# Running norm, router and shared expert of a tile inside the next tile's scan, in a selective-scan and expert kernel

**Profile.** One profiled execution on the slowest core, in us unless ns is written; L12 is line 12 of the kernel. 1 busy time (PEld: TensorE's weight loads), 2 busy tenths in 40 slices (PEclk: granted clock), 3 DMA queues, 4 the chain that ended last, 5 costly groups with the idle time before them and its releaser, 6 DMA issues.

```text
span 2011.1 us, 23869 instructions
## 1 busy us (share of the span) xinstructions
PE 1577.8 (78%) x6593; PEld 917.2 (46%) x6594; DVE 1156.2 (57%) x1828; ACT 946.7 (47%) x1769; POOL 1093.9 (54%) x511
## 2 busy tenths in 40 slices
PE   7486887868778677786664987997399999999990
PEld 2121221312223122221113655665399999999980
DVE  3298898888988889888892322432122222222226
ACT  3676676666776666765531322331133333333333
POOL 0598888998989989889871444344011111111114
PEclk9698987979989799897796989999699999999995
DMA  4643426444254443544415200010455555555537
GB/s 121 146 103 98 105 59 141 106 99 110 59 131 106 100 110 70 130 96 107 110 35 192 71 32 21 21 42 22 142 183 180 183 183 183 183 183 180 179 116 253
DMA packets 135129, 235.70 MB, mean 117 GB/s; under 512 B 29248, under 2 KB 66608, under 8 KB 134944
## 3 DMA queue, kind: packets, MB, share of 16 engines
q1 hardware_dynamic: 126544, 217.28, 39.3%
q0 software_dynamic: 8528, 17.77, 2.6%
HBM read 193.76 MB, written 41.24 MB: 117 GB/s over the span
## 4 chain that ended last, share of the span: by engine, by line
PE 41%; POOL 26%; DVE 11%; issue 9%; ACT 6%; another core or an unknown queue 4%; DMA 2%; SPq 1%; ACTq 0%; POOLq 0%; DVEq 0%
POOL X L425 15%; PE psH L1471 13%; PE psP L1482 12%; POOL X L438 5%; DVE psH L1011 4%; PE psP L1393 3%; PE psH L1402 3%; PE psP L1355 3%; DVE X L1022 2%; POOL ud L410 2%; POOL spe L407 2%; POOL spr L408 2%; POOL ud L413 1%; DVE X L1011 1%
## 5 line engine op out<-in xcount | busy, mean ns | idle before, releaser
L425 POOL TENSOR_TENSOR X<-rep,B 128x2048 f32<-128x2048 f32 x128 | 576.9, 4526 | 98.8 <-DMA rep<-ud_dram 64.7
L1344 PE MATMUL psA<-X,gsum 128*32 128x512 f32 x1024 | 338.2, 657 | 207.4 <-DVE X L1022 190.6
L828 ACT ACTIVATE psH<-rep,A_q 128x512 f32<-128x512 f32 x512 | 350.1, 689 | 169.9 <-DVE X L1022 157.9
L501 POOL DMA_INDIRECT con_dram<-eo,dest x71 | 68.0, 957 | 488.5 <-ACT eo L922 488.5
L1011 DVE TENSOR_TENSOR_SCAN psH<-psH,X 128x512 f32<-128x512 f32 x192 | 233.2, 1220 | 87.3 <-POOL X L425 81.4
L1471 PEld LDWEIGHTS psH<-nTb,ew_s 128*128 128x128 f32 x2272 | 267.0, 193 | 3.6
L1471 PE MATMUL psH<-nTb,ew_s 128*128 128x128 f32 x2272 | 267.2, 276 | 0.0
L1344 PEld LDWEIGHTS psA<-X,gsum 128*32 128x32 f32 x1024 | 45.8, 112 | 485.0 <-DVE X L1022 409.9
L1011 DVE TENSOR_TENSOR_SCAN psH<-psH,carry,X 128x512 f32<-128x512 f32 x192 | 244.2, 1280 | 32.8 <-POOL X L425 30.9
L1022 DVE TENSOR_TENSOR X<-psH,C 128x512 f32<-128x512 f32 x384 | 258.4, 673 | 0.0
L1482 PE MATMUL psP<-ew_s,hT 128*128 x1136 | 257.0, 379 | 0.7 <-DVE eb L1220 0.7
(11 more groups left out here) (170 smaller groups left out, 1826.0 us busy)
## 6 DMA issues: line engine op xcount, KB each, us to landing
ew_s<-in_L_ffn_ew_dram SPq DMA_DIRECT2D x79, 1024.0 KB, 5.0
rep<-ud_dram SPq DMA_DIRECT2D x128, 512.0 KB, 8.7
ud_dram<-ud SPq DMA_DIRECT2D x32, 512.0 KB, 2.6
xb<-rows_dram SPq DMA_DIRECT2D x71, 128.0 KB, 4.0
B<-bc_dram SPq DMA_DIRECT2D x128, 64.0 KB, 6.3
C<-bc_dram SPq DMA_DIRECT2D x128, 64.0 KB, 7.2
con<-con_dram SPq DMA_DIRECT2D x16, 512.0 KB, 8.8
out_dram<-xall SPq DMA_DIRECT2D x8, 512.0 KB, 2.9
```

The costliest lines, as they stand in the source:

```text
L425: nc.gpsimd.tensor_tensor(X[:, Q % NX], rep[:, g % 2, 1], B4[:, f:f + 1, :].broadcast_to([P, NR, TC]), ALU.mult).then_inc(bx_ready, 1)
L828: nc.scalar.activation(psH[:, r, :], rep[:, g % 2, 0, r, :], ACT.Exp, scale=A_q[:, c, r, f:f + 1]).then_inc(dA_ready, 1)
L1344: ins = nc.tensor.matmul(psA[r * GJ:(r + 1) * GJ, g % 2, :], gsum[:], X[:, Q % NX, r, :], start=False, stop=(f == NF - 1), skip_group_chec ...
```

**Timings so far.**

| what | value |
|---|---|
| time, median of 3 runs | 2022.22 us (2021.38 to 2024.87) |
| time of the profiled execution | 2013.44 us |
| its span in the trace | 2011.1 us |
| busy in the span: TensorE, VectorE, GpSimd, ScalarE | 1577.8, 1156.2, 1093.9, 946.7 us |
| mean granted TensorE clock | 0.892 |

**Computes.**

```python
# x: (4, 1024, 256); all float32
h = x * rsqrt(mean(x*x) + 1e-5) * norm_scale              # then h @ w_in, w_in: (256, 1024)
xs, res = split(h @ w_in); res = silu(res)                # 512 channels each
xs = silu(causal_depthwise_conv(xs, conv_w) + conv_b)     # 4 taps
delta, B, C = split(xs @ w_xproj)                         # 16, 16, 16
delta = softplus(delta @ w_dt + b_dt)
ys = scan over time of  s = exp(delta*A)*s + (delta*xs)*B # 16 states a channel
x = layernorm(x + x + ((sum_n ys*C + xs*D) * res) @ w_out)

normed = x * rsqrt(mean(x*x) + 1e-8) * norm_weight
shared = relu(normed @ sw1 + sb1) @ sw2 + sb2             # 256 -> 1024 -> 256
probs = sigmoid(normed @ router_w.T); top 2 of 8 experts, weights scores/(sum + 1e-6)
routed = weighted sum over both of  relu(normed @ ew1[e] + eb1[e]) @ ew2[e] + eb2[e]
out = layernorm(x + shared + routed)
```

**Change tried.** The second stage is gone as a stage of its own. The work of a tile in it (residual, norm, router, choice, positions, shared expert) is cut into pieces that are put into the steps of the next tile's scan (the gate and the output projection early, the norm in steps 3 to 9, router and up projections from step 10 on), and its end, with the scatters, into the tile after that; tables by step (PE_STEPS, ACT_STEPS, DVE_STEPS) hold the order. Rows are held in a ring of two tiles (xrow), loaded anew from DRAM; a scattered row carries its weights, token and expert number, and there is no second array of metadata. Layer norm and RMS norm are folded into one scale and bias on ScalarE. The sum of row and shared expert goes to DRAM (acc_dram) and comes back for the last stage. The scan's buffers and ew2 share one allocation, so ew2 is loaded once the last state has been summed. The step of each four whose product with C is on GpSimd is now the second, not the last, and the state sum has one PSUM bank, not two. In the third stage VectorE works out weight and destination of each block's rows (meta).

```diff
-    con_dram = nc.dram_tensor("con_dram", [1 + TOPK * T, O], F32).ap()
+    acc_dram = nc.dram_tensor("acc_dram", [T, O], F32).ap()
+
+
+    ROW = D + 4
+    rows_dram = nc.dram_tensor("rows_dram", [ROWS, ROW], F32).ap()
+
+
+    CON = T + 1
+    con_dram = nc.dram_tensor("con_dram", [TOPK * CON, O], F32).ap()
...
+        xrow = sb("xrow", [P, 2, NSUB, ROW])
+        sw1_s = sb("sw1_s", [P, DC, H])
+        sw2_s = sb("sw2_s", [P, HC, O])
...
-        PE_PREP = {1: [("T", 0), ("T", 1)], 2: [("I", 0), ("I", 1)], 3: [("C", 0), ("I", 2)],
-                   4: [("C", 1), ("I", 3)], 5: [("C", 2)], 6: [("C", 3)],
-                   8: [("X", 0), ("I", 4)], 9: [("D", 0), ("D", 1)], 10: [("I", 5)], 11: [("I", 6), ("I", 7)],
-                   NQ: [("D", 2), ("D", 3)]}
-        OUT_AT = 7
...
-        for k in range(NT):
+        PE_STEPS = {0: ([("D", 2, 0)], [("D", 3, 0), ("N", 5, -2), ("U", 7, -2)]),
+                    1: ([("T", 0, 1)], [("T", 1, 1), ("N", 6, -2)]),
+                    2: ([("O", 0, -1)], [("O", 1, -1), ("N", 7, -2)]),
+                    3: ([("I", 0, 1)], [("I", 1, 1), ("I", 4, 1)]),
+                    4: ([("C", 0, 1)], [("I", 2, 1), ("I", 5, 1)]),
+                    5: ([("C", 1, 1)], [("I", 3, 1), ("I", 6, 1)]),
+                    6: ([("C", 2, 1)], [("I", 7, 1)]),
+                    7: ([("C", 3, 1)], []),
+                    8: ([], [("X", 0, 1)]),
+                    9: ([("D", 0, 1)], [("D", 1, 1), ("R", 0, -1), ("R", 1, -1)]),
+                    10: ([], [("L", 0, -1), ("U", 0, -1)]),
+                    11: ([("U", 1, -1)], [("N", 0, -1)]),
+                    12: ([("U", 2, -1)], [("N", 1, -1), ("U", 3, -1)]),
+                    13: ([("N", 2, -1)], [("P", 0, -1), ("U", 4, -1)]),
+                    14: ([("N", 3, -1)], [("U", 5, -1)]),
...
+        KEPT = [f for f in range(NF) if f != OFF]
+        SUMS = [0, 2, OFF, 3]
 
...
+            def scatter(k, part):
+
+                pool.wait_ge(rows_ready, k + 1)
+                settled(pool)
+                for at in range(2 * part, 2 * part + 2):
+                    j, s = at // NSUB, at % NSUB
+                    nc.gpsimd.indirect_dma_start(
+                        out=rows_dram, out_offset=bass.IndirectOffsetOnAxis(ap=slots_now[:, j, s:s + 1], axis=0),
+                        in_=xrow[:, k % 2, s, :], in_offset=None).then_inc(scattered, 16)
+
...
-                        output_step(k * CH + q // NF - 1)
+                    if q % NF == 3:
+                        output_step(k * CH + q // NF)
                     if q in (4, 6):
                         input_chunk(k, q // 2)
+                    if k >= 2 and q in SCATTER_AT:
+                        scatter(k - 2, SCATTER_AT[q])
                     if q in (13, 14) and k + 1 < NT:
                         input_chunk(k + 1, q - 13)
-            output_step(NT * CH - 1)
...
+            def load_xr(k):
+                pwait(sp, k - 1, ("T", DC - 1))
+                sp.dma_start(xr[:], rows_of(k)).then_inc(xr_here, 16)
+
+            def load_x(k):
+                if k >= 2:
+                    sp.wait_ge(scattered, SCATTERS * (k - 1))
+                    sp.wait_ge(acc_done, 4 * (k - 1))
+                sp.dma_start(xrow[:, k % 2, :, 0:D], rows_of(k)).then_inc(x_here[k % 2], 16)
+
+            def store_acc(k, h):
+                sp.wait_ge(acc_done, 4 * k + 2 * h + 2)
+                to = acc_dram[k * TC + h * 2 * P:k * TC + (h + 1) * 2 * P, :]
+                sp.dma_start(to.rearrange("(s p) d -> p s d", p=P), ob[:]).then_inc(acc_out, 16)
...
+            sp.dma_start(sb2_s[:], sb2.rearrange("(a n) -> a n", a=1)).then_inc(s_w2, 16)
             for k in range(NT):
-                load_rep(k, 1)
+                if k:
+                    load_rep(k, 1)
+                if k + 2 < NT:
+                    load_xr(k + 2)
                 store_ud(k, 2)
+                if k >= 2:
+                    store_acc(k - 2, 1)
                 load_rep(k, 2)
                 store_ud(k, 3)
+                load_x(k)
                 load_rep(k, 3)
                 if k + 1 < NT:
...
+            sp.wait_ge(y_acc, NT * NQ)
             for e in range(E):
                 sp.dma_start(ew2_s[:, e], ew2[e].rearrange("(c p) n -> p c n", p=P)).then_inc(s_w3, 16)
-
-            sp.wait_ge(s_c2, SETUP2)
...
+            def root(k):
+                act.wait_ge(v_ready, k + 1)
+                nc.scalar.activation(spread[:, 1], spread[:, 0], ACT.Sqrt).then_inc(sq_ready, 1)
+
+            def normalize(k, i):
+                act.wait_ge(nb_ready, k + 1)
+                for s in range(2 * i, 2 * i + 2):
+                    row = xrow[:, k % 2, s, 0:D]
+                    ins = nc.scalar.activation(row, row, ACT.Identity, scale=spread[:, 2, 0, s:s + 1],
+                                               bias=nbias[:, 0, s:s + 1])
+                ins.then_inc(nrm_ready, 1)
...
+            def relu_up(k, i):
+                src = pwait(act, k, ("U", i))
+                after(act, o_done, k * UPS + i - 1)
+                for m in range(2):
+                    ins = nc.scalar.activation(hT2[:, i % 2, m, :], src[:, m * 2 * P:(m + 1) * 2 * P], ACT.Relu,
+                                               bias=vec("sb1", (i % PER_HALF) * 2 + m))
+                    if m == 0:
+                        ins.then_inc(relu_done, 1)
+                ins.then_inc(p_free[bank_of(k, ("U", i))], 1)
...
+                         (1, 0): [(dt_in, 0, 3)], (1, 2): [(relu_up, -2, 7)],
+                         (2, 0): [(read_rows, 1, 0), (dt_exp, 0, 1)], (2, 1): [(read_rows, 1, 1), (dt_ln, 0, 1)],
+                         (2, 2): [(dt_one_plus, 0, 1)], (2, 3): [(dt_less_one, 0, 1)],
+                         (4, 0): [(read_in, 1, 0)], (4, 2): [(read_in, 1, 1)], (4, 3): [(read_in, 1, 4)],
+                         (5, 1): [(read_conv, 1, 0)], (5, 2): [(read_in, 1, 2)], (5, 3): [(read_in, 1, 5)],
+                         (6, 1): [(read_conv, 1, 1)], (6, 2): [(read_in, 1, 3)], (6, 3): [(read_in, 1, 6)],
+                         (7, 1): [(read_conv, 1, 2)], (7, 2): [(read_in, 1, 7)],
+                         (8, 0): [(read_conv, 1, 3)], (8, 1): [(root, -1), (silu_xs, 1), (silu_gate, 1)],
+                         (9, 1): [(normalize, -1, 0)], (9, 2): [(read_proj, 1)], (9, 3): [(normalize, -1, 1)],
+                         (10, 0): [(dt_in, 1, 0)], (10, 1): [(dt_in, 1, 1)],
+                         (10, 2): [(read_nT, -1, 0)], (10, 3): [(read_nT, -1, 1)],
+                         (11, 0): [(dt_exp, 1, 0)], (11, 1): [(read_logits, -1), (dt_ln, 1, 0)],
+                         (11, 2): [(dt_one_plus, 1, 0)], (11, 3): [(dt_less_one, 1, 0), (relu_up, -1, 0)],
+                         (12, 0): [(relu_up, -1, 1)], (13, 0): [(relu_up, -1, 2)], (13, 2): [(relu_up, -1, 3)],
+                         (14, 1): [(read_slots, -1)], (14, 2): [(relu_up, -1, 4)],
+                         (15, 0): [(norm_row, 2, 0)], (15, 1): [(norm_row, 2, 1)],
+                         (15, 2): [(norm_row, 2, 2), (relu_up, -1, 5)], (15, 3): [(norm_row, 2, 3)]}
+            GATES_0 = {(1, 1): [(read_in, 0, 4)], (1, 2): [(read_in, 0, 5)], (1, 3): [(read_in, 0, 6)],
+                       (2, 0): [(read_in, 0, 7)], (3, 1): [(silu_gate, 0)]}
+
...
+            def stats(k, s):
+                if s % 2 == 0:
+                    evacuated(dve, k, ("O", s // 2))
+                link.done(nc.vector.bn_stats(out=st6[:, s, :], in_=xrow[:, k % 2, s, 0:D]))
...
+            def add_rows(k, h, i):
+                s = 2 * h + i
+                dve.wait_ge(o_done, k * UPS + (h + 1) * PER_HALF)
+                link.wait()
+                after(dve, acc_out, 16 * (2 * k + h))
+                nc.vector.scalar_tensor_tensor(out=ob[:, i, :], in0=xrow[:, k % 2, s, 0:D], scalar=nbias[:, 1, s:s + 1],
+                                               in1=psS[:, i * O:(i + 1) * O], op0=ALU.mult,
+                                               op1=ALU.add).then_inc(acc_done, 1)
...
+            DVE_STEPS = {(1, 0): [(gate, -1, 3)], (5, 0): [(gate, 0, 0)], (9, 0): [(gate, 0, 1)], (13, 0): [(gate, 0, 2)],
+                         (2, 2): [(residual, -1, 0)], (3, 0): [(residual, -1, 1)],
+                         (3, 1): [(add_rows, -2, 1, 0)], (3, 2): [(add_rows, -2, 1, 1)],
+                         (3, 3): [(stats, -1, 0), (stats, -1, 1)], (4, 0): [(stats, -1, 2)], (4, 1): [(stats, -1, 3)],
+                         (4, 2): [(moments, -1)], (4, 3): [(variances, -1)], (7, 3): [(inverses, -1)],
+                         (8, 0): [(biases, -1)], (10, 3): [(prob_one, -1)], (11, 0): [(prob_inverse, -1)],
+                         (11, 1): [(equal, -1)], (11, 2): [(greater, -1)], (11, 3): [(ties, -1)],
+                         (12, 0): [(beaten, -1)], (12, 1): [(ranks, -1)], (12, 2): [(chosen, -1)], (12, 3): [(tops, -1)],
+                         (13, 3): [(pick_all, -1)], (14, 0): [(sums, -1)],
```

(228 more changed lines are left out.)

713 lines of the change are left out of this document (300 added, 413 removed), and 1 row of the table PE_STEPS.

**Predicted.** Merged scan tiles were taken to be bounded by VectorE, GpSimd and TensorE, nearly tied. The 375 us stretch less 105 in the scan and 90 left over saves 180 us, 2022 to 1842; with new traffic 1848 us, range 1790 to 1915.

**After the run.** The edit hardly moved the run time (+0.4%).

The changed kernel takes 2027.93 us (median, 2021.04 to 2032.57) against 2019.49 us for the kernel before, each the median of 42 executions: ratio 1.004, 95% interval 1.0029 to 1.005. It is 0.4% slower, where about 174 us less had been forecast.

The account below looks back on a forecast made before the run.

Parts of the forecast that it names:

- The stretch between scan and experts: Between last scan tile and first expert block: 375 us shrink to 90, last tile about 45 and table part about 45.
- eight tiles of 37 us and 58 us of tables and loads: Second stage before the change: eight tiles bounded by TensorE, then tables, zeroing and first loads, together the 375 us.
- A merged scan tile: Scan tile carrying a second-stage tile: 137 us, 15 more than about 122, times seven makes 105 us.
- The term that was too small: VectorE's time in a merged scan tile: 118 to 126 us, with some 4 us of normalizing passes moved to ScalarE.
- three engines near their limit: Merged scan tile: VectorE 118 to 126 us, GpSimd about 117, TensorE about 125, overlapping imperfectly.
- stalls in TensorE's queue: Scan: in-order TensorE pieces stall behind other engines, 165 us a merged tile, cost 300 us, about 2040 us; slower: chance 0.05.
- The expert stage: Expert and last stages: stay as long as they are, give or take 10 us.

**Why the prediction was wrong.**

Forecast were 1848 us, 1790 to 1915; measured were 2027.93. The main cause: the merging removed 300 us as it was meant to, but two new waits ate it up. VectorE's small instructions wait for GpSimd's large ones in the scan: when they were replaced by reductions, which do not wait, the scan was 131 us and the kernel 125 us shorter. And a store's landing was put into the loop of the expert stage: with that wait moved back to its old place the kernel was 81 us shorter. With both out it took 1816.5 us in one execution instead of 2028.

- The stretch between scan and experts was said to shrink from 375 us to 90. It went from 375.8 to 75.9. This step was right, and 14 us on the careful side. (Its parts, eight tiles of 37 us and 58 us of tables and loads, add up to 354; a tile took nearly 40, and by that its 33 us of TensorE and 14.5 of VectorE a tile would be 35 and 15.7.)
- A merged scan tile was put at 15 us more (105 us in seven tiles). The scan grew by 211.5 us, 30 a tile. This is the first step that failed. The sum had taken the durations that VectorE's small instructions have where they stood before, in a stage in which GpSimd does little but issue scatters, 15.5 of 40 us, and carried them into a stage in which GpSimd is busy 78% of the time, 60% with products of 4.5 us (480 to 1080 us of the changed kernel). The term that was too small is VectorE's: put at 118 to 126 us a merged tile (101 to 108 of 120 us taken to a tile of 122, and 10.5 added, are 113 to 120, so the working was a few us high), it came to 138 (629.88 of 700 us busy, at 153.6 us a tile). With reductions in their place, which have one SBUF input and do not wait, it came to 114, a tile in the middle took 136 us where 137 had been put, and the scan grew by 80 us, 11.4 a tile: the work itself and the imperfect overlap had been estimated well, even a little too high.
- The forecast counted engine time and found three engines near their limit. TensorE was not the one: with the waits gone it was busy 604 of 700 us, in the changed kernel only 553. The prediction had seen one way to a slower kernel, stalls in TensorE's queue at 165 us a tile and about 2040 us in all. That its time is near the 2028 measured is luck. A tile took 153.6 us in the changed kernel (from GpSimd's first softplus product of one tile to the same two tiles later, (711.11 - 403.97) / 2), the scan grew by 211 us and not 300, and the rest came from the expert stage, which that way left alone. The run with reductions left TensorE's work and its order as they were and was 125 us shorter, so the queue was not what did it.
- The expert stage was said to stay as long as it was, give or take 10 us. It grew by 91.7 us, the second step that failed. The diff shows it: the wait for the store of the block two earlier had stood just before the second bias add of a block, and now stands in front of the computation of the next block's metadata, before that add. So the store has one block less to land in: 5.5 us of landing, 0.6 of metadata, 0.4 of bias, 0.5 of weighting and the hand-overs between make 8.5 us, more than TensorE's 7.25. The forecast kept the stage as it was; four new instructions of 0.15 to 0.22 us are nothing in it, and the wait in front of them was not looked at.
- The start was not in the sum. It came 13.9 us later, since in the changed kernel TensorE waits for router weights that stand in the load queue behind 3.5 MB of rows; loaded earlier, the kernel took 15 us less.
- The terms of the miss: 106 us more than put down in the scan, 92 in the expert stage, 14 at the start, 2 in the rest, less 14 in the stretch between. They make 200 us; the profiled execution was 19.3 us longer than that of before, and the sum had said 180 shorter.

What no run shows is how fast a kernel can be that keeps the reference's computation and avoids the waits in the scan. The runs with reductions leave out the norm's bias and the choice of experts, for which they use constants and copies; their times show what the waits cost, and are not those of a usable kernel.

**What to carry to other kernels.**

When work moves from a quiet stage into a busy one, its durations do not move with it: before summing VectorE's instructions, sort them by where their inputs lie, and price those with two inputs in SBUF (and copies, casts and scalar operations within SBUF) at a wait for the GpSimd instruction that runs at the time. Here that came to 1.3 us each in the mean for the 126 extra products in the kernel before, and to 1.5 us each for the 15 instructions a tile in the changed kernel; one that meets an idle GpSimd costs nothing more. Look for this in busy time and in the means of tiny instructions, since the profile does not show it as idle. And when an instruction is moved in a loop, move its wait in the mind too: count the blocks between a store and the first instruction that waits for it, on an engine that works in order.

**What the runs showed of the hardware.**

Put into the scan of the kernel before, where GpSimd mostly runs products of 128x2048 elements (4.5 us), a VectorE product of 4 elements a partition with both inputs in SBUF took 1.44 us in the mean over 126 of them and up to 4.6 us, against 0.14 us for a reduction of the same size in the same places. The 46 that began while GpSimd ran nothing took at most 0.15 us; the 80 that began during a product of GpSimd all ended within 0.1 us of the end of one. In the changed kernel scalar operations, casts and copies from SBUF to SBUF were held too (2.0, 2.2 and 2.0 us in the mean); scans, products and adds with an operand in PSUM, reductions, reciprocals and statistics were not.

The Trainium skill, page "SBUF — State Buffer", section "Who interferes with whom", says that VectorE and GpSimd share a pair of ports under an exclusive lock, that a VectorE instruction with two SBUF inputs contends for it with a GpSimd instruction that reads SBUF, as does a copy, cast or scalar operation in a two-port mode, and that a reduction never does on this chip. The traces agree, with the numbers above. They agree also where it looks otherwise: one comparison of 256 elements with both inputs in SBUF took at most 0.42 us in all of its eight executions, and in the seven of the scan GpSimd ran nothing when it began, while the next comparison of the same size and inputs took up to 3.0 us.

One thing goes beyond that section of the Trainium skill, by which the one that issues first has the pair "for the whole instruction": the wait can span several GpSimd instructions. The product that began at 748.23 us was let through only after three products of GpSimd in a row, 14.1 us later, although the first of them began 0.6 us after it; the GpSimd instruction running at 748.23 us was the issue of a scatter. The same line was held for 14.1 us in three of the seven tiles, each time from the issue of a scatter over three products. Most waits are shorter: of the 80 held products in the kernel before, 77 were let through when the running product of GpSimd ended and 3, which had begun 0.05 us before that, when the next one did. Why VectorE was passed over in these and in the long waits no run shows. GpSimd itself was hardly slowed: its products took 4.54 us in the changed kernel and 4.53 before.
